# Attention stages with an order of steps for each engine, and mask rows moved by two queues

## What was changed

Each engine gets its own order of steps (`PE_PERIOD` and three more). TensorE turns the next rows (x) ahead of mask and scores. VectorE's maximum (M) and subtraction (L) become separate steps, with the output sum (P) ahead of the second subtraction. Waits are moved with the steps: x waits for the output sum of three tiles back, key waits for its input and the sum of two back, project waits for xT of four ahead. In the constants stage the late weights are issued ahead of the mask rows, and the first mask's 12 moves are shared by the sync and scalar queues; the second mask's 12 are issued in stage a behind its third context load.

```diff
@@ -224,6 +224,11 @@
                     pool.tensor_tensor(into[:, r], into[:, r], k.rs[:, r], ALU.add).then_inc(added, 1)
 
 
+def mask_row(k, m, j, r):
+
+    return (k.mask_terms[32 * r + j:32 * r + j + 1, m, :].rearrange("p (b n) -> p b n", n=SC), k.mask_parts[:, m, j, :])
+
+
 def load_constants(nc, k):
 
     with nc.Block() as block:
@@ -236,14 +241,19 @@
                 sp.dma_start(k.pack[name][:, :], k.dram[name]).then_inc(k.early_loaded, 16)
             sp.dma_start(k.pack["w_a"][:, :], k.dram["w_a"]).then_inc(k.weights_loaded, 16)
             sp.dma_start(k.rows[:, :], k.dram["rows"].partition_broadcast(P)).then_inc(k.weights_loaded, 16)
-            for m in range(2):
-                for j in range(MASK_ROWS):
-                    sp.wait_ge(k.mask_split, MASK_ROWS * m + j + 1)
-                    for r in range(4):
-                        sp.dma_start(k.mask_terms[32 * r + j:32 * r + j + 1, m, :].rearrange("p (b n) -> p b n", n=SC),
-                                     k.mask_parts[:, m, j, :]).then_inc(k.mask_moved, 16)
             for name in ("w_b", "w_c", "w_d", "w_e", "w_f"):
                 sp.dma_start(k.pack[name][:, :], k.dram[name]).then_inc(k.late_loaded, 16)
+            for j in range(MASK_ROWS):
+                sp.wait_ge(k.mask_split, j + 1)
+                for r in (0, 1):
+                    sp.dma_start(*mask_row(k, 0, j, r)).then_inc(k.mask_moved, 16)
+
+        @block.scalar
+        def _(act):
+            for j in range(MASK_ROWS):
+                act.wait_ge(k.mask_split, j + 1)
+                for r in (2, 3):
+                    act.dma_start(*mask_row(k, 0, j, r)).then_inc(k.mask_moved, 16)
 
         @block.gpsimd
         def _(pool):
@@ -321,14 +331,13 @@
             return sc[:, :, :].rearrange("p r (a n) -> p (r a) n", a=2)[:, :, b * NK:(b + 1) * NK]
 
 
-        ENTER = ["n"] + ["B"] * first
-        FRONT = ["x", "v", "q", "k"]
-        SCORE = ["K", "S", "M0", "M1", "E0", "E1", "Z0"]
-        TURN = ["Z1", "T0", "T1", "O"]
-        PERIOD = ["Z1", "K", "S", "M0", "P", "T0", "x", "E0", "v", "q", "M1", "T1", "k", "E1", "Z0", "n", "O"] + ["B"] * first
-        assert sorted(PERIOD) == sorted(ENTER + FRONT + SCORE + TURN + ["P"])
-        ahead = {name: n for n, group in enumerate((["P"], TURN, SCORE, FRONT, ENTER)) for name in group}
-        AHEAD = {name: ahead[name] for name in PERIOD}
+        ahead = {name: n for n, group in enumerate((
+            ["P"], ["Z1", "T0", "T1", "O"], ["K", "S", "M0", "M1", "L0", "L1", "E0", "E1", "Z0"], ["x", "v", "q", "k"], ["n", "B"])) for name in group}
+        in_order = lambda *names: {name: ahead[name] for name in names}
+        PE_PERIOD = in_order("x", "K", "S", "v", "q", "T0", "P", "T1", "k", "O")
+        ACT_PERIOD = in_order("x", "n", "q", "T0", "E0", "T1", "k", "E1", "O")
+        DVE_PERIOD = in_order("Z1", "M0", "L0", "M1", "P", "L1", "Z0")
+        POOL_PERIOD = in_order("Z1", "q", "Z0", "B") if first else in_order("Z1", "q", "Z0")
 
         zeroed, stats, std_made, rstd_made = sem("zeroed"), sem("stats"), sem("std_made"), sem("rstd_made")
         bias_steps, bias_copied = sem("bias_steps"), sem("bias_copied")
@@ -354,6 +363,11 @@
                 reused(sp, k_done, i - 2)
                 sp.dma_start(cx[:, j, :, 1:SC + 1], k.dram["ctxT"][:, tile(i, 2 * SC)].rearrange("p (b n) -> p b n", b=2))\
                     .then_inc(ctx_ready[j], 16)
+                if first and i == 2:
+                    sp.wait_ge(k.mask_split, 2 * MASK_ROWS)
+                    for m in range(MASK_ROWS):
+                        for r in range(4):
+                            sp.dma_start(*mask_row(k, 1, m, r)).then_inc(k.late_mask_moved, 16)
 
         @block.gpsimd
         def _(pool):
@@ -381,7 +395,7 @@
                 pool.wait_ge(xq_ready, i + 1)
                 pool.tensor_tensor(k.xs[:, tile(i)], k.xs[:, tile(i)], bias_rows[:, :], ALU.add).then_inc(biased, 1)
 
-            unrolled(pool, {"q": q, "Z0": normalise(0), "Z1": normalise(1), **({"B": bias} if first else {})}, AHEAD)
+            unrolled(pool, {"q": q, "Z0": normalise(0), "Z1": normalise(1), "B": bias}, POOL_PERIOD)
 
         @block.scalar
         def _(act):
@@ -447,7 +461,7 @@
 
             act.preload_act_table_set("exp_and_others")
             act.wait_ge(rstd_made, 2)
-            unrolled(act, {"n": norm_in, "x": x, "q": q, "k": key, "E0": exp(0), "E1": exp(1), "T0": turn(0), "T1": turn(1), "O": attended}, AHEAD)
+            unrolled(act, {"n": norm_in, "x": x, "q": q, "k": key, "E0": exp(0), "E1": exp(1), "T0": turn(0), "T1": turn(1), "O": attended}, ACT_PERIOD)
 
         @block.vector
         def _(dve):
@@ -459,11 +473,14 @@
             mean = k.mv[:, :].rearrange("p (t two) -> p t two", two=2)[:, :, 0]
             dve.scalar_tensor_tensor(nm[:, :], mean, -1.0, rstd[:, :], ALU.mult, ALU.mult).then_inc(rstd_made, 1)
 
-            def shift(b):
-
+            def highest(b):
                 def step(i, j):
                     dve.wait_ge(s_done, i + 1)
                     dve.tensor_reduce(mx[:, b, :], scores_of(b), AX.X, ALU.max).then_inc(max_ready, 1)
+                return step
+
+            def lower(b):
+                def step(i, j):
                     dve.wait_ge(max_ready, 2 * i + b + 1)
                     reused(dve, t_done, 2 * NHALF * (i - 2) + NHALF * (b + 1))
                     dve.tensor_tensor(pr[:, j, b, :, :], scores_of(b), mx[:, b, :].unsqueeze(2).to_broadcast([P, NPAIR, NK]),
@@ -487,7 +504,7 @@
                 dve.wait_ge(sum_ready, i + 1)
                 dve.bn_stats(k.st[:, bass.ds(6 * i, 6)], into[:, tile(i)])
 
-            unrolled(dve, {"M0": shift(0), "M1": shift(1), "Z0": sums(0), "Z1": sums(1), "P": add_out}, AHEAD)
+            unrolled(dve, {"M0": highest(0), "M1": highest(1), "L0": lower(0), "L1": lower(1), "Z0": sums(0), "Z1": sums(1), "P": add_out}, DVE_PERIOD)
 
         @block.tensor
         def _(pe):
@@ -515,7 +532,7 @@
 
             def x(i, j):
                 pe.wait_ge(xq_ready, i + 1)
-                reused(pe, sum_ready, i - 2)
+                reused(pe, sum_ready, i - 3)
                 reused(pe, k_ready, i)
                 pe.transpose(xT_p, xq[:, :], k.c["ident"]).then_inc(x_turned, 1)
 
@@ -542,6 +559,11 @@
                 mm.then_inc(q_done, 1)
 
             def key(i, j):
+                if own_keys:
+                    pe.wait_ge(xT_ready, i + 1)
+                else:
+                    pe.wait_ge(*loaded(i))
+                reused(pe, sum_ready, i - 2)
                 for t in range(taps):
                     a = 1 + t - taps // 2
                     mm = pe.matmul(k_p.rearrange("p (b n) -> p b n", b=2), wk[t], keys_in(i)[:, :, a:a + NK],
@@ -603,6 +625,7 @@
 
             def project(i, j):
 
+                pe.wait_ge(xT_ready, min(i + 4, NT))
                 pe.wait_ge(k_ready, min(i + 3, NT))
                 reused(pe, sum_ready, i)
                 if not first:
@@ -616,11 +639,11 @@
                 mm.then_inc(out_done, 1)
 
             if mask_terms is not None:
-                pe.wait_ge(k.mask_moved, 16 * 24)
+                pe.wait_ge(k.mask_moved if first else k.late_mask_moved, 16 * 4 * MASK_ROWS)
             steps = {"x": x, "v": value, "q": query, "k": key, "S": scores, "T0": turn(0), "T1": turn(1), "O": attend, "P": project}
             if mask_terms is not None:
                 steps["K"] = mask
-            unrolled(pe, steps, AHEAD)
+            unrolled(pe, steps, PE_PERIOD)
 
 
 def scan_stage(nc, k):
@@ -1931,8 +1954,8 @@
         k.turn_dram = nc.dram_tensor("turned_rows", (B, S, P), F32).ap()
         k.early_loaded, k.weights_loaded, k.late_loaded, k.const_made, k.const_ordered = (
             ctx.enter_context(nc.semaphore(n)) for n in ("early_loaded", "weights_loaded", "late_loaded", "const_made", "const_ordered"))
-        k.mask_loaded, k.mask_steps, k.mask_split, k.mask_moved = (
-            ctx.enter_context(nc.semaphore(n)) for n in ("mask_loaded", "mask_steps", "mask_split", "mask_moved"))
+        k.mask_loaded, k.mask_steps, k.mask_split, k.mask_moved, k.late_mask_moved = (
+            ctx.enter_context(nc.semaphore(n)) for n in ("mask_loaded", "mask_steps", "mask_split", "mask_moved", "late_mask_moved"))
         c = k.c
         taps = lambda w: [w[:, t * P:(t + 1) * P] for t in range(KS)]
         load_constants(nc, k)
```

## The program it belongs to

```python
# first: query and source convolved with 3 taps, 16 heads of 8, source = ctx (32, 128, 128)
q = _split_heads(_conv1d_same(query_input, Wq, bq)) * D ** (-0.5)
k = _split_heads(_conv1d_same(source_input, Wk, bk))
v = _split_heads(_conv1d_same(source_input, Wv, bv))
logits = jnp.einsum('bhqd,bhkd->bhqk', q, k) + mask * -1000000000.0
weights = jax.nn.softmax(logits, axis=-1)
attn = jnp.einsum('bhqk,bhkd->bhqd', weights, v)
return attn.transpose(0, 2, 1, 3).reshape(q.shape[0], -1, H) @ Wo + bo
# second and third: plain products in place of the convolutions
ca = _mha(input_tensor, ctx_tensor, ctx_attn_mask, cq_w, cq_b, ck_w, ck_b, cv_w, cv_b)
x = _self_output(ca, input_tensor, co_w, co_b, co_g, co_be)
sa = _mha(x, x, None, sq_w, sq_b, sk_w, sk_b, sv_w, sv_b)
```

## Baseline

| what | us |
|---|---|
| three runs of the kernel | 1692.98 median (1682.97 to 1703.82) |
| the profiled execution's own time, and its span | 1694.13, 1692.2 |
| all engines leave the constants stage | 26.8 |
| output sum of the first and last tile, stage a | 69.0, 214.5 |
| first output sum of dc, last of ds | 592.1, 857.9 |

### Profiler output for the unedited kernel

The page is one execution under the profiler, slowest core; times in us unless marked ns, Lnnn a source line. Parts: engine busy times, 40 slices in busy tenths (PEclk is TensorE's granted clock), DMA queues, the critical chain, the costliest instruction groups (busy, mean ns, idle before and its releaser), DMA issues. The chain is left out here.

```text
span 1692.2 us, 43917 instructions
## 1 busy us (share of the span) xinstructions
PE 1271.7 (75%) x18120; PEld 962.6 (57%) x18120; DVE 1037.0 (61%) x2316; ACT 741.8 (44%) x1416; POOL 421.2 (25%) x356
## 2 busy tenths in 40 slices
PE   1888847776675588778876388888888887479997
PEld 1777722223454477566665276777776776346664
DVE  1677759997786699746645345444444443456665
ACT  1565557662354477645635333434343431322221
POOL 1455425561000455424400212121111211100000
PEclk9999979897898699959979689989899996579999
DMA  5000000000000000000000100000000000000001
GB/s 206 14 17 14 1 10 1 1 0 1 1 0 1 19 17 17 2 1 2 2 1 7 44 3 4 3 3 3 3 3 3 3 3 3 1 15 19 19 19 34
DMA packets 21297, 21.98 MB, mean 13 GB/s; under 512 B 2768, under 2 KB 19840, under 8 KB 20608
## 3 DMA queue, kind: packets, MB, share of 16 engines
q1 hardware_dynamic: 21120, 19.42, 3.8%
HBM read 16.72 MB, written 2.10 MB: 11 GB/s over the span
## 5 line engine op out<-in xcount | busy, mean ns | idle before, releaser
L1842 PE MATMUL s_up<-s_xT,s_expert_weights 128*128 128x512 f32 x272 | 130.2, 602 | 3.5 <-DMA s_expert_weights<-in_experts_dram 3.5
L909 PE MATMUL b_y_bank<-b_states_c,all_pack_cst 128*128 128x512 f32 x128 | 84.7, 748 | 45.0 <-DVE b_states_c L866 44.8
L1586 DVE SCALAR_TENSOR_TENSOR m_features<-m_exp,m_relu 128x512 f32<-128x512 f32 x64 | 44.0, 688 | 119.3 <-ACT m_relu L1517 119.2
L1626 DVE TENSOR_TENSOR m_masked<-m_lower,all_pack_cst 128x1024 f32<-128x1024 f32 x64 | 78.3, 1224 | 62.7 <-PE m_lower L1448 62.7
L1536 ACT ACTIVATE m_inverse_T<-m_change 128x512 f32<-128x512 f32 x64 | 38.2, 598 | 158.0 <-PE m_change L1436 158.0
L1830 ACT ACTIVATE s_gates<-s_up,s_expert_weights 128x512 f32<-128x512 f32 x68 | 46.7, 687 | 133.5 <-PE s_up L1842 133.5
L1556 POOL TENSOR_TENSOR m_q_factors<-all_pack_cst,m_c 128x512 f32<-128x512 f32 x16 | 16.8, 1047 | 352.5 <-DVE m_c L1603 352.5
L1448 PE MATMUL m_lower<-m_inverse,m_k_products 32*128 32x64 f32 x2048 | 77.4, 289 | 32.2 <-ACT m_outT L1543 17.9
L694 POOL TENSOR_TENSOR b_inverse_u<-b_inverse,b_sqrt_delta_x 128x512 f32<-128x512 f32 x64 | 79.6, 1274 | 86.5 <-ACT b_inverse L755 86.5
L1448 PEld LDWEIGHTS m_lower<-m_inverse,m_k_products 32*128 32x128 f32 x2048 | 68.6, 199 | 42.8 <-issue 23.6
L1856 PEld LDWEIGHTS s_down<-s_down_weights,s_gated 128*128 128x128 f32 x544 | 71.3, 191 | 32.9 <-issue 31.8
(11 more groups left out here) (413 smaller groups left out, 3342.7 us busy)
## 6 DMA issues: line engine op xcount, KB each, us to landing
s_expert_weights<-in_experts_dram SPq DMA_DIRECT2D x17, 193.5 KB, 2.4
all_pack_w_e<-in_w_e_dram SPq DMA_DIRECT2D x1, 2056.0 KB, 13.1
a_context<-in_ctxT_dram SPq DMA_DIRECT2D x16, 128.0 KB, 2.2
dc_context<-in_ctxT_dram SPq DMA_DIRECT2D x16, 128.0 KB, 2.2
all_pack_w_d<-in_w_d_dram SPq DMA_DIRECT2D x1, 1408.0 KB, 9.6
all_rows<-in_rows_dram SPq DMA_DIRECT2D x1, 1088.0 KB, 8.5
all_pack_w_c<-in_w_c_dram SPq DMA_DIRECT2D x1, 1026.0 KB, 6.3
turned_rows<-all_x_tiles SPq DMA_DIRECT2D x4, 256.0 KB, 2.3
```

Of the source, the lines that this page charges most:

```text
L909: pe.matmul(yp[:, s // NSTATE % 2, :], k.c["ident"], hc[:, s % 2, :], start=False, stop=s % NSTATE == NSTATE - 1).then_inc(added, 1)
L1626: dve.tensor_tensor(Ym[:, :, :, :], Yp[:, :, 0:256].rearrange("p q (g n) -> p q g n", n=64), k.c[f"lvl{l}"].unsqueeze(1).unsqueeze(1).to_b ...
L1842: mm = pe.matmul(up[:, c % 2, h, :], w[j]["fc1"][:, h * F1:(h + 1) * F1], xT[:, c * 512:(c + 1) * 512], start=True, stop=True)
```

## Measured

New time over old: 0.9704, so faster.

The changed kernel takes 1639.68 us (median of four runs, 1637.56 to 1644.16), the kernel before 1688.72 us on the same chips: a ratio of 0.9704 with a 95% interval of 0.9658 to 0.9749, 49 us less. (The 1692.98 us given above are the median of three runs of the kernel before; with the fourth it is 1688.72.) The profiled execution took 1644.16 us, its span is 1642.2 us.

What follows compares the result with a forecast made beforehand. Stages run one after another, so each stage's gain reaches the end unless the granted TensorE clock gives it back. Gains of 12 + 14 + 3 + 9 = 38 us gave 1655 us, range 1634 to 1677.

Steps and rivals of the forecast that it cites:

- The start: Constants stage and first convolution: late weights go out ahead of the mask moves, gaining about 12 us.
- The late weights fill the gap in which the DMA engines idled: At the start: the context still queues behind the weights, but these fill idle DMA time; about 12 us.
- The first stage: First attention stage: period from 10.14 to about 9.0 us, counted as 0.9 us in 15 periods, 14 us.
- The second stage: Second attention stage: period 8.51 us with 0.4 us idle, VectorE full, so only 3 us gained.
- The third stage: Third attention stage: period 7.40 us with 1.63 us VectorE idle; 0.6 us in 15 periods, 9 us gained.
- The loop: Third attention stage: output sum through second subtraction, exponential and TensorE products to output product, about 6.7 us.
- turning the rows ahead hides the copy: Third attention stage: turning next rows ahead of the scores hides the copy value products wait for; within its 9 us.
- The danger that was named: Attention and memory stages: clock falls to 0.84, waits add 1 us a period, ending at 1730 us; chance 0.03.

## Looking back

### Why the prediction came out as it did

The prediction said 1655 us (1634 to 1677), with 38 us gained: 12 at the start, 14 in the first attention stage, 3 in the second, 9 in the third. Measured were 1639.7 us, 49 us less than the 1688.7 of the kernel before on the same chips (the forecast was counted from 1693.0). Direction and places were right, and the time lay in the range; the sizes of all four terms were off, the first too large, the other three too small.

**Main cause.** 45 of the 50 us between the two traces lie in the three attention stages: 20.0, 6.9 and 18.0 us; 9.4 us lie ahead of the first output sum; the untouched stages were 4.3 us longer. With the orders of steps and their waits changed alone, the start left as it was, the kernel took 1638.0 us against 1693.6 (ratio 0.968, 0.963 to 0.972), with the same attention periods as the full change. In the first attention stage the old period of 10.14 us was a closed chain: output sum, turn of the next rows into the same PSUM bank, value, query, turn and key products, key copy, second exponential, sum, maximum, subtraction, output sum. The change puts turn, value and query products ahead of the output product, lets the turn wait for an older output sum and leaves only the key products behind the recent one. That cut this part of the chain from 3.5 to 0.7 us; TensorE then ran 60.0 of 60 us, where it had run 52.1, and the period became 8.63 us. That the chain is what held the old period is read from the timeline, and a lengthening of it by one maximum, in the kernel before, brought the 11.26 us that it says; how the gain divides between the new places, the older wait and the other engines' orders was not measured.

**The start: 12 us forecast, 8.5 us at the first convolution.** That the constants stage would close near 14 us was right (14.0). "The late weights fill the gap in which the DMA engines idled" was too simple: mask rows and first contexts now stood behind those weights, TensorE waits for both, and they came slowly. With the sync queue's mask moves put back ahead of the weights, still on two queues, the first convolution began at 29.4 us instead of 31.4. With the start changed alone the kernel took 1680.8 us against 1693.6 (ratio 0.991, 0.988 to 0.994); by the stages of its trace some 8 us of that are the start, and the rest lies in stages that were not touched.

**The first stage: 14 us forecast, 20.0 measured.** The mechanism was there. The new period was put at 9.0 us, 0.3 above the 8.7 that the prediction itself gave for TensorE's work, and it became 8.63: 0.37 us too long, over 15 periods 5.6 of the 6 us. The step from the steady difference (10.14 - 9.0 = 1.14) down to 0.9 a period, because the mean period was only 9.7, was of the right kind and nearly of the right size: measured are 1.51 us between the steady periods and 1.33 between the means (9.70 and 8.37), and 15 times the latter is 20 us. That 8.63 lies so near 8.7 is in part luck: with the turn of the rows moved behind the scores the period was 8.44 us, with TensorE busy all the time as well, so 8.7 was not the floor of its work. VectorE's work, put at 8.4 us, is 8.1 by the old period less its wait (10.14 - 2.06); nothing hung on it.

**The second stage: 3 us forecast, 6.9 measured.** "VectorE is full, with 0.4 us idle" gave too little by its own numbers: 0.4 us in 15 periods is 6 us, and half of it was counted without a reason. The steady period fell from 8.51 to 7.81, by 0.70: 0.52 us is the wait for the exponential, between reciprocal and sum (0.64 us start to start before, 0.12 after). The rest lies in starts that follow closer: a maximum's successor started 1.24 us after it where it was its own subtraction, 1.13 where it was the output sum. The mean fell by 0.48 us only, as the last periods became longer; there TensorE had a stretch at the lower clock. The split, maximum and subtraction as steps of their own with the output sum ahead of the second subtraction, was needed here: with that subtraction put back behind its maximum, and all else changed, this stage's mean period was 8.91 us, worse than the 8.25 of before.

**The third stage: 9 us forecast, 18.0 measured.** The loop was named rightly (output sum, second subtraction, exponential, attended copy, value and query products, turn, output product) and mis-sized: put at 6.7 us, it runs at 6.46. From 7.40 that is 0.94 us a period, where 0.7 would have followed from 6.7 and 0.6 was counted; between the means it is 1.04 us (7.20 and 6.16), 15.6 us over the stage, as the first period, 9.43 us in the kernel before with a stretch at the lower clock, became a steady one as well. Another 2.5 us came from the fill of the pipeline, which was not counted. The statement that turning the rows ahead hides the copy was right: with the turn put back behind the scores the mean period rose from 6.16 to 6.75 us, 9 us over the stage. In the first stage, whose value products do not read the turned rows, that move shortened the period, from 8.63 to 8.44 us.

**What the split is worth.** The prediction did not separate the split of maximum and subtraction from the orders. Alone in the kernel before it costs 48 us (1741.7 against 1693.6, one run). Some 29 us of that are the closed chain, one maximum longer (10.14 to 11.26 us in the first stage, 8.51 to 9.64 in the second), and some 17 a lower granted clock: seven periods of the first stage took 12.90 us, and each of them held a stretch at 1.2 GHz. In the new orders the split is worth about 24 us of periods (one run), of which the second stage has 17. It is neither good nor bad by itself: it moves the output sum 1.2 us later, and that pays only where nothing urgent waits for it.

**The danger that was named**, a lower clock from denser matmuls and new waits, did not come: the granted clock was 0.98 and 0.99 in the first stage, 0.93 and 0.92 in the second, 0.88 and 0.92 in the third. The clearest fall came with idle time and not with density: in the first stage of the kernel with the split alone TensorE was busy 80 us of 100 instead of 87, and the clock was 0.93 instead of 1.00. The memory stage took 520.1 us before and 527.3 after (granted clock 0.89 and 0.86), but 518.9 us (0.88) with the same new orders and the old start. Over all eight traces it took 518.9 to 523.5 us where the clock was 0.88 or 0.89, and 527.0 to 527.7 where it was 0.86 or 0.87, so those 7 us go with the clock of that stage. That they are a price of the change is not shown, and what sets that clock was not tried.

### What to carry to other kernels

When several engines pass tiles around, write the loop down from one step to the same step a period later, from the timeline of both engines, and see which wait in it is for a shared buffer rather than for data: here the steps behind such a wait were moved ahead of it and the wait relaxed, and no instruction became shorter. Compare a steady period with a steady period and a mean with a mean; 15 times the difference of the means is what the stage gains between its first and last output sum, and what the fill ahead of the first one gains comes on top. A busy share of 100% is no floor either: another order of the same steps took 0.19 us less a period, at the same share. Moving a step later on its engine is free only if no one waits for it; try it with the other orders as they will be, because alone it can have the opposite sign. And look at the granted clock of a slowed stage: what seems a longer wait may be in part a slower clock.

### What was not expected of the hardware

In the second stage, start to start, a VectorE instruction came 1.13 us after one of 1.22 us when it did not need its result (maximum, then output sum), and 1.24 us after one of 1.21 us when it waited for it (maximum, then its subtraction in the kernel before). Busy times add up to more than the time they take: TensorE and VectorE durations in these rows overlap their successors.

Where TensorE waited more, it was granted less clock here: with the split alone it was busy 80 us of 100 instead of 87, and seven of thirteen steady periods of the first stage held a stretch at the lower level and took 12.90 us instead of 11.26.

A second queue saved issue time, not transfer time: six moves took 4.15 us to issue on the sync queue and six 3.82 us on the scalar queue side by side, where 24 had taken 15.24 us on one, but their landings came 13.4 and 12.3 us after issue in the median, behind the same weights. The Trainium skill, "DMA: Bandwidth & Descriptors", section Issuing engines are not separate DMA queues, says that queues of different engines share the same 16 DMA engines and save only the time to initiate; the trace agrees.
